# Another order of the engines where the projections pass into the attention units, with a multiply moved to POOL

## The chip, the cores and the metric

The kernel runs on all 8 cores of one Trainium2 chip. Each core computes four of the 32 sequences on its own; the cores don't talk to each other. The time is device microseconds (us) of the slowest core. A core has TensorE (PE: matrix products and transposes), VectorE (DVE), ScalarE (ACT), GpSimd (POOL) and SyncE (SP, which here only issues DMAs). Each engine works through its own list of instructions in order, and the lists are tied to each other by semaphores.

## The reference

The input x holds 32 sequences of 32 tokens with 512 features. Four layers are added to it one after the other: a low-rank adapter (L0), a chosen 512x512 matrix (L1), a matrix with a chosen low-rank part (L2), and attention over a paged cache (L3). All four pick by index and sequence.

```python
x = x + L0(x); x = x + L1(x); x = x + L2(x)
q, k, v = x @ Wq.T, x @ Wk.T, x @ Wv.T           # 32 heads of q, 8 of k and v, 128 wide
q, k = rmsnorm(q) * q_norm_w, rmsnorm(k) * k_norm_w   # over the 128 of each head
q, k = rope(q, pos), rope(k, pos)                # pos = cache length + token
k_all = concat(k_cache[block_table], k)          # 512 cached keys and 32 new ones
v_all = concat(v_cache[block_table], v)
p = softmax(q @ k_all.T * 128 ** -0.5 + mask)    # cached keys beyond the length are masked
x = x + (p @ v_all) @ Wo.T
```

Four heads of q share one head of k and v. All is float32.

## The kernel before, in words

A core has T = 128 tokens, which fill the 128 partitions. After L0 to L2 (up to 34 us or so) come the **projections**: 12 blocks of 512 columns, 1 MB of weights each, in the order two of K, two of V, eight of Q (`project`, blocks 0 to 11). SP loads them; blocks 4 to 7 have homes of their own (`w_more`), the others share a ring of four (`w_in`). Each K and Q block n (n = 0, 1 are K, 2 to 9 are Q) goes through a chain:

- ScalarE squares its four heads out of PSUM (`square`, L465) and takes a first inverse root by logarithm and exponential (`first_root`, L473 and L476).
- DVE's `rotate` adds a constant to the sums (L694, a tensor_scalar on 128x4) and multiplies the block by the cosine and the sine tables (L697, twice, into `r_cos` and `r_sin`); `root` refines the inverse root by one Newton step (L705, L708, L713, on 128x4).
- The two halves are added crosswise (`add_halves`, L279 and L280): on DVE inside `root` for n < 4, on POOL for the others.
- DVE's `scale_rotated` multiplies by the inverse root and by the square root of 128 into `r_out` (L727). For n < 8 it calls `root` first.
- TensorE's `turn_qk` transposes the four heads (L953) in the middle of a later projection; ScalarE rounds the result to a high part (`store_qk`), DVE takes the low part (`split_q_low`).

Then come 32 **units**, one for each sequence and head of k: `turn_k` transposes the cached keys (L972), ScalarE and DVE split them (`split_k_high`, L498, and `split_k_low`, L790), POOL copies the new keys beside them (`place_new_keys`, L374 and L375), `scores` makes six products, DVE's `reduce` scales, masks and takes the minimum (L749, into `sm` and `sm_min`), ScalarE's `exponentials` follows (L505), DVE's `normalise` divides by the sum (L759, L765, L766), `turn_p` transposes the probabilities (L999), ScalarE copies them (`copy_pt`), and `values` multiplies them with the cached values. Every four units the new values are added, and ScalarE and DVE split the result (`o_high`, L526, and `o_low`). The **output** blocks come last.

Nothing plans this at run time: the order on every engine is written out by hand. The passage, where the last projections, the last Q blocks and the first units interleave, is the part written line by line. TensorE's order there is `turn_k(0)`, project 10, `scores(0)`, `turn_k(1)`, project 11 with `turn_k(2)` inside, `scores(1)`, `turn_p(0)`, `scores(2)`, `turn_k(3)`, `turn_k(4)`, `values(0)`, then the loop over units from 3 on with `turn_qk(8)` behind `scores(3)` and `turn_qk(9)` behind `scores(6)`.

POOL also issues the gathers of cached keys and values by indirect DMA (L341). A gather stands in POOL's order, so it leaves when what is ahead of it is done. The keys of sequence 0 come in two halves, each behind a wait for a weight block, which spaces the traffic; those of sequence 1 and 3 share memory with the second weight buffers.

`stat[:, p]` with p = n % 2 holds the sums and roots of a block, and `r_cos`, `r_sin` and `r_out` have two places as well; the semaphore `rn_done` counts the multiplies into `r_out`, and `kn_placed` the units whose new keys are in place.

Of the kernel before, what the change touches and what calls it, by code (L numbers as in the profile page):

```python
# [15 lines left out]
ALU = mybir.AluOpType  # L16
# [61 lines left out]
def build(nc, a, out):  # L78
    with ExitStack() as ctx:
# [149 lines left out]
        def heads(ap):  # L229
            return ap.rearrange("p (h d) -> p h d", h=REP)  # L230
# [108 lines left out]
        def _(pool):  # L339
# [15 lines left out]
            def gather_values(b):  # L355
                gather(v_buf[b % 2][:].rearrange("p c n -> p (c n)"), a["v_rows"], kv_idx[:, b:b + 1], v_in[b])

            def split_high_ahead(c):

                q, part = c // KC, c % KC  # L360
                if c == 0:

                    pool.wait_ge(kt_done, HK)
                if part == 0:
                    pool.wait_ge(*block_ready(NPRO + q))
                nc.gpsimd.tensor_copy(w_hi[:, q % 2, chunk(part)], w_in[:, (NPRO + q) % WRING, chunk(part)]).then_inc(w_hi_pool, 1)
# [13 lines left out]
            pool.wait_ge(idx_ready, 3)  # L380
            for h, m in enumerate((KB + VB, KB + VB + 2)):

                pool.wait_ge(*block_ready(m))
                gather(k_buf[0][:, 2 * h:2 * h + 2].rearrange("p c n -> p (c n)"), a["k_pairs"], k0_idx[:, h:h + 1], k_in[0])
# [3 lines left out]
            for n in range(4, KB + QB):  # L388
                pool.wait_ge(roped, n + 1)
                add_halves(nc.gpsimd, n)  # L390
                if n == 6:
                    gather_values(0)
                elif n == 7:

                    pool.wait_ge(proj_done, 2 * WRING)
                    gather_keys(1)
                elif n == 8:
                    place_new_keys(2)
                    place_new_keys(3)
            place_new_keys(4)  # L400
            gather_values(1)
            for s in range(5, UNITS):
# [10 lines left out]
                place_new_keys(s)  # L413
                if s == 6:
                    pool.wait_ge(rn_done, KB + QB)
# [17 lines left out]
        def _(act):  # L433
# [124 lines left out]
            split_k_high(2)  # L558
            square(9)
            exponentials(1)  # L560
            copy_pt(0)
            split_k_high(3)
            first_root(9)
            exponentials(2)
            for s in range(3, DEEP):
                split_k_high(s + 1)
                if s == 3:
                    store_qk(8)
                elif s == 6:
                    store_qk(9)  # L570
                copy_pt(s - 2)
                if s - 2 == GROUP - 1:
                    copy_new(0)
                if s - 3 == GROUP - 1:
                    o_high(0)
                exponentials(s)
            split_k_high(DEEP + 1)
# [20 lines left out]
        def _(dve):  # L598
# [78 lines left out]
            for n in range(2):  # L677
                for h in range(2):
                    cols = slice(HALF * h, HALF * (h + 1))
                    nc.vector.tensor_tensor(rope_c[:, n, cols], cos_t[:], norm_w[:, n, cols], ALU.mult)  # L680
                    ins = nc.vector.scalar_tensor_tensor(rope_s[:, n, cols], sin_t[:], 1.0 - 2.0 * h,
                                                         norm_w[:, n, cols], ALU.mult, ALU.mult)
# [7 lines left out]
            def rotate(n):  # L690
                m, p = qk_block(n), n % 2
                st = stat[:, p]
                dve.wait_ge(sq_done, REP * (n + 1))
                nc.vector.tensor_scalar(st[:, SUM], st[:, SQ], HD * EPS, None, ALU.add).then_inc(sum_done, 1)  # L694
                for dst, tab in ((r_cos, rope_c), (r_sin, rope_s)):
# [20 lines left out]
            def scale_rotated(n):  # L716

                p = n % 2
                st = stat[:, p]
                if n < KB + QB - 2:  # L720
                    root(n)
                dve.wait_ge(summed, n + 1)
                dve.wait_ge(rstd_done, n + 1)
                if n >= 2:

                    dve.wait_ge(qk_turned, n - 1)
                nc.vector.scalar_tensor_tensor(  # L727
                    heads(r_out[:, p]), heads(r_cos[:, p]), HD ** 0.5, st[:, RSTD].unsqueeze(2).to_broadcast([P, REP, HD]),
                    ALU.mult, ALU.mult).then_inc(rn_done, 1)

# [76 lines left out]
            for n in range(4, 7):  # L807
                rotate(n)
                split_q_low(n - 1)
                scale_rotated(n)  # L810
            rotate(7)
            split_k_low(0)
            split_q_low(6)
            scale_rotated(7)
            reduce(0)
# [9 lines left out]
            split_k_low(3)  # L825
            scale_rotated(8)
            normalise(1)
            for s in range(3, UNITS + 3):
# [8 lines left out]
                if s >= DEEP and s + 2 < UNITS:  # L837
                    split_k_low(s + 2)
                if s == 5:
                    scale_rotated(9)  # L840
                elif s == 6:
                    split_q_low(9)
# [13 lines left out]
        def _(pe):  # L856
# [201 lines left out]
            scores(1)  # L1058
            turn_p(0)
            scores(2)  # L1060
            turn_k(3)
            turn_k(4)
            values(0)
            for s in range(3, UNITS):
                scores(s)
                if s >= DEEP and s + 2 < UNITS:
                    turn_k(s + 2)
                if s == 3:
                    turn_qk(8)
                elif s == 6:  # L1070
                    turn_qk(9)
# [83 lines left out]
```

## Time and profile before

| what | us |
|---|---|
| median of 3 runs (lowest, highest) | 201.48 (200.87, 201.54) |
| the profiled execution | 201.86 |
| its span, slowest core (core 5) | 200.1 |
| spans of the 8 cores | 197.4 to 200.1 |
| busy on core 5: PE, DVE, ACT, POOL | 179.1, 129.9, 110.5, 58.9 |

The span runs from the first to the last instruction of a core; the device time is longer by what lies around it. In the rows, a number that begins a line of a timeline is the start in us from the span's start, and the next one the duration. A bracket at the end gives the time that the engine stood idle before the instruction, and who released it. An instruction that waits for access to memory on its own engine shows a longer duration, not a bracket. Ends of matrix products are modelled, and products overlap: four transposes listed as 0.60 take 0.44 of TensorE's time. The granted TensorE clock is 0.997 to 1.000 of full speed on all cores.

### The profile page before, as it was taken

What the parts mean: (1) busy time and instruction counts of PE and PEld (TensorE: products, weight loads), DVE (VectorE), ACT (ScalarE), POOL (GpSimd) and SP (SyncE); (2) the same over time, 40 slices, a digit from 0 to 9 for tenths busy, and PEclk for the clock granted to TensorE, in tenths of its full rate; (3) what the DMA queues carried; (4) which work ended last, traced back from release to release, by engine and by line L of the source; (5) the groups of instructions that cost most, each with busy time, mean ns of one, the idle gap of its engine ahead of it and who ended that gap; (6) DMA issues with size and microseconds to landing.
All of it is one profiled execution on the core that took longest, in us unless ns stands there. A gap on an engine that the chain in (4) does not pass through costs nothing.

```text
span 200.1 us, 3409 instructions; the slowest of 8 cores (197.4 to 200.1 us)
## 1 busy us (share of the span) xinstructions
PE 179.1 (90%) x1132; PEld 147.1 (74%) x1132; DVE 129.9 (65%) x349; ACT 110.5 (55%) x291; POOL 58.9 (29%) x118
## 2 busy tenths in 40 slices
PE   2530989999998999899999999999999999999993
PEld 2430248444443456589989999999999999999993
DVE  2053024191399789999888887979788786057770
ACT  2006010352456577788677677767877666258751
POOL 3780000001113244470311453441456540002220
PEclk9999999999999999999999999999999999999999
DMA  6999899999999928999798899608425924006601
GB/s 72 288 321 327 229 313 310 324 308 347 318 324 328 360 106 246 264 356 240 270 313 282 285 324 211 242 0 276 175 72 170 367 54 183 0 3 208 211 0 52
DMA packets 7856, 45.41 MB, mean 227 GB/s; under 512 B 1152, under 2 KB 2688, under 8 KB 4000
## 3 DMA queue, kind: packets, MB, share of 16 engines
q1 hardware_dynamic: 5504, 24.13, 37.6%
q0 software_dynamic: 2192, 20.97, 32.9%
q8 instruction: 9, 0.15, 0.3%
q10 hardware_dynamic: 144, 0.10, 0.2%
q14 instruction: 7, 0.06, 0.1%
HBM read 44.41 MB, written 0.26 MB: 223 GB/s over the span
## 4 chain that ended last, share of the span: by engine, by line
PE 52%; DVE 2%; ACT 1%; issue 1%; POOL 1%; ACTq 0%
PE ps L858 39%; PE ps L999 6%; PE ps L972 5%; DVE sm L749 1%; PE ps L1006 0%; DVE k_lo L790 0%; POOL r_cos L279 0%; ACT pr L505 0%; POOL r_cos L280 0%; DVE r_out L727 0%; DVE r_sin L697 0%; DVE r_cos L697 0%; ACT k_hi L498 0%; PE ps L953 0%; ACT r_out L595 0%
## 5 line engine op out<-in xcount | busy, mean ns | idle before, releaser
L858 PE MATMUL ps<-pt,v_buf 128*128 128x128 f32 x256 | 33.8, 275 | 0.0
L858 PEld LDWEIGHTS ps<-pt,v_buf 128*128 128x128 f32 x256 | 31.2, 192 | 0.0
L858 PE MATMUL ps<-w_in,x_t 128*128 128x512 f32 x64 | 29.1, 594 | 0.9 <-DMA w_in<-in_l_w 0.9
L505 ACT ACTIVATE pr<-sm,sm_min 128x544 f32<-128x544 f32 x32 | 24.0, 749 | 5.3 <-DVE sm_min L749 5.2
L498 ACT CAST k_hi<-ps 128x512 fp32r<-128x512 f32 x32 | 18.6, 584 | 13.3 <-PE ps L972 13.3
L273 POOL TENSOR_TENSOR w_lo<-w_in,w_hi 128x512 fp32r<-128x512 f32 x11 | 14.5, 1322 | 38.5 <-ACT w_hi L537 27.8
L749 DVE CUSTOM_DVE_ANT_0 sm<-ps,mask 128x544 f32<-128x544 f32 x32 | 23.1, 721 | 2.8 <-issue 1.9
L790 DVE TENSOR_TENSOR k_lo<-ps,k_hi 128x512 fp32r<-128x512 f32 x32 | 22.0, 689 | 3.9 <-ACT k_hi L498 3.9
L465 ACT ACTIVATE sq_out<-ps 128x128 f32<-128x128 f32 x40 | 11.1, 277 | 22.8 <-PE ps L858 21.8
L858 PE MATMUL ps<-k_hi,qo_hi 128*128 128x288 f32 x64 | 21.7, 338 | 1.6 <-DVE sm_min L749 1.5
L858 PEld LDWEIGHTS ps<-w_in,x_t 128*128 128x128 f32 x64 | 11.5, 190 | 12.7 <-issue 11.0
L514 ACT COPY pt<-ps 128x512 f32<-128x512 f32 x32 | 18.2, 570 | 3.4 <-PE ps L999 3.4
L999 PE MATMUL ps<-consts_sb,pr 128*128 128x128 f32 x128 | 19.4, 274 | 0.0
L972 PE MATMUL ps<-consts_sb,k_buf 128*128 128x128 f32 x128 | 19.0, 272 | 0.0
L858 PE MATMUL ps<-k_hi,qo_lo 128*128 128x288 f32 x64 | 18.4, 287 | 0.0
L858 PE MATMUL ps<-k_lo,qo_hi 128*128 128x288 f32 x64 | 18.3, 287 | 0.0
L766 DVE TENSOR_SCALAR pr<-pr,row_inv 128x512 f32<-128x512 f32 x32 | 15.9, 496 | 0.0
L972 PEld LDWEIGHTS ps<-consts_sb,k_buf 128*128 128x128 f32 x128 | 14.7, 140 | 1.1 <-DVE k_lo L790 0.6
L273 DVE TENSOR_TENSOR w_lo<-w_in,w_hi 128x512 fp32r<-128x512 f32 x21 | 13.4, 693 | 2.9 <-ACT w_hi L537 2.9
L999 PEld LDWEIGHTS ps<-consts_sb,pr 128*128 128x128 f32 x128 | 14.7, 141 | 0.6 <-DVE pr L766 0.2
L537 ACT CAST w_hi<-w_in 128x512 fp32r<-128x512 f32 x24 | 13.1, 617 | 3.5 <-PE ps L858 3.5
L858 PE MATMUL ps<-w_more,x_t 128*128 128x512 f32 x32 | 14.4, 592 | 0.0
(106 smaller groups left out, 335.0 us busy)
## 6 DMA issues: line engine op xcount, KB each, us to landing
w_in<-in_l_w SPq DMA_DIRECT2D x16, 1024.0 KB, 11.4
w_more<-in_l_w SPq DMA_DIRECT2D x4, 1024.0 KB, 22.5
w<-in_l_w SPq DMA_DIRECT2D x1, 1024.0 KB, 8.2
v_new<-v_tok SPq DMA_DIRECT2D x16, 32.0 KB, 10.0
w2a<-in_l_a SPq DMA_DIRECT2D x1, 320.0 KB, 6.6
x_t<-in_x_t SPq DMA_DIRECT2D x1, 256.0 KB, 4.5
w0b<-in_l_b SPq DMA_DIRECT2D x1, 256.0 KB, 5.5
w0a<-in_l_a SPq DMA_DIRECT2D x1, 256.0 KB, 6.0
```

The costliest lines, as they stand in the source:

```text
L273: ops.tensor_tensor(w_lo[:, q % 2, chunk(part)], w_in[:, (NPRO + q) % WRING, chunk(part)], w_hi[:, q % 2, chunk(part)].bitcast(F32), ALU.s ...
L465: nc.scalar.activation(sq_out[:], ps[:, PROJ[m], tile(h)], ACT.Square, accum_out=stat[:, n % 2, SQ, h:h + 1]).then_inc(sq_done, 1)
L498: nc.scalar.copy(k_hi[:, s % 2, 0:L], ps[:, KT_BANK[s]]).then_inc(k_hi_done, 1)
L505: nc.scalar.activation(pr[:, s % 2, 0:KEYS], sm[:, s % 2], ACT.Exp, bias=sm_min[:, s % 2:s % 2 + 1], scale=-1.0, accum_out=row_sum[:, s % ...
L514: nc.scalar.copy(pt[:, s % 2], ps[:, PT_A]).then_inc(pt_copied, 1)
L537: nc.scalar.copy(w_hi[:, q % 2, chunk(part)], w_in[:, m % WRING, chunk(part)]).then_inc(w_hi_done, 1)
L749: nc.vector.tensor_tensor_reduce(out=sm[:, p], in0=ps[:, 0:2].rearrange("p b n -> p (b n)")[:, SC:SC + KEYS], in1=mask[:, b % 2], scale=-S ...
L766: nc.vector.tensor_scalar(pr[:, p, 0:L], pr[:, p, 0:L], row_inv[:, p:p + 1], None, ALU.mult).then_inc(p_normed, 1)
L790: nc.vector.tensor_tensor(k_lo[:, s % 2, 0:L], ps[:, KT_BANK[s]], k_hi[:, s % 2, 0:L].bitcast(F32), ALU.subtract).then_inc(k_lo_done, 1)
L858: return nc.tensor.matmul(o, lhsT, rhs, start=start, stop=stop)
L972: ins = nc.tensor.transpose(ps[:, KT_BANK[s], tile(c)], k_buf[b][:, c, tile(k)], ident)
L999: ins = nc.tensor.transpose(ps[:, PT_A, tile(c)], pr[:, s % 2, tile(c)], ident)
```

## The change

- POOL gets a `scale_rotated` of its own for n = 4 to 9, a tensor_tensor multiply with the inverse root spread over the 128 elements of a head; DVE keeps the one for n < 4. It stands behind POOL's `add_halves(n)` for n = 4 to 7, behind `place_new_keys(3)` for n = 8, and between `place_new_keys(5)` and `place_new_keys(6)` for n = 9.
- The square root of 128 moves into the cosine and sine tables, so the multiply has two operands.
- DVE calls `root(n)` directly behind `rotate(n)` for n = 4 to 6, and behind `split_k_low(0)` for n = 7; `rotate(n)` waits, for n of 6 and more, until POOL has multiplied block n - 2.
- The two gathers of sequence 0's keys wait for blocks 6 and 7 in place of 4 and 6; the gather of its values stands behind block 5 in place of 6.
- TensorE: `turn_k(3)` moves ahead of `scores(2)`; then come `values(0)`, `turn_k(4)`, and `turn_qk(8)` ahead of `scores(3)`.
- ScalarE: `copy_pt(0)` ahead of `exponentials(1)`, `split_k_high(4)` ahead of `exponentials(2)`, `store_qk(8)` right behind it, `first_root(9)` one unit later, and `o_high(0)` behind `exponentials(6)` in place of ahead of it.

```diff
+            def scale_rotated(n):            # POOL
+                pool.wait_ge(summed, n + 1)
+                pool.wait_ge(rstd_done, n + 1)
+                pool.wait_ge(qk_turned, n - 1)
+                nc.gpsimd.tensor_tensor(
+                    heads(r_out[:, n % 2]), heads(r_cos[:, n % 2]),
+                    stat[:, n % 2, RSTD].unsqueeze(2).to_broadcast([P, REP, HD]), ALU.mult).then_inc(rn_done, 1)
...
-            for h, m in enumerate((KB + VB, KB + VB + 2)):
+            for h, m in enumerate((6, 7)):
...
                 add_halves(nc.gpsimd, n)
-                if n == 6:
+                if n < 8:
+                    scale_rotated(n)
+                if n == 5:
                     gather_values(0)
...
                     place_new_keys(3)
+                    scale_rotated(8)
...
                 place_new_keys(s)
-                if s == 6:
+                if s == 5:
+                    scale_rotated(9)
+                elif s == 6:
...
+            copy_pt(0)                       # ScalarE
             exponentials(1)
-            copy_pt(0)
             split_k_high(3)
-            first_root(9)
+            split_k_high(4)
             exponentials(2)
+            store_qk(8)
             for s in range(3, DEEP):
-                split_k_high(s + 1)
-                if s == 3:
-                    store_qk(8)
+                if s > 3:
+                    split_k_high(s + 1)
+                if s == 4:
+                    first_root(9)
...
                 copy_pt(s - 2)
                 if s - 2 == GROUP - 1:
                     copy_new(0)
+                exponentials(s)
                 if s - 3 == GROUP - 1:
                     o_high(0)
-                exponentials(s)
...
                 dve.wait_ge(sq_done, REP * (n + 1))      # DVE, rotate
+                if n >= 6:
+                    dve.wait_ge(rn_done, n - 1)
...
             for n in range(4, 7):
                 rotate(n)
+                root(n)
                 split_q_low(n - 1)
-                scale_rotated(n)
             rotate(7)
             split_k_low(0)
+            root(7)
             split_q_low(6)
-            scale_rotated(7)
...
-            scale_rotated(8)
             normalise(1)
...
             turn_p(0)                        # TensorE
+            turn_k(3)
             scores(2)
-            turn_k(3)
+            values(0)
             turn_k(4)
-            values(0)
+            turn_qk(8)
             for s in range(3, UNITS):
                 scores(s)
                 if s >= DEEP and s + 2 < UNITS:
                     turn_k(s + 2)
-                if s == 3:
-                    turn_qk(8)
-                elif s == 6:
+                if s == 6:
                     turn_qk(9)
```

## Rows read from the trace of the kernel before

**Rows 1.** Spans and granted clock of the cores.
```profile
core 1: 200.0 us, clock 1.000
...
core 5: 200.1 us, clock 0.998
```
**Rows 2.** Windows, core 1: length, busy PE, PEld, DVE, ACT, POOL, clock, DMA share, GB/s.
```profile
83.00:106.00 23.00, 21.43 (x178) 20.37 (x177) 21.36 (x60) 17.61 (x45) 6.87 (x20) 1.00 0.88 294
106.00:150.00 44.00, 44.00 (x388) 44.00 (x387) 35.97 (x101) 32.47 (x73) 17.00 (x46) 1.00 0.62 205
```
**Rows 3.** Waits of PE, core 5: us in total, times, longest.
```profile
PE ps L858 <- DMA w_in<-in_l_w: 0.9, 1, 0.9
```
**Rows 4.** Timeline of PE, core 1: start, duration, instruction, [idle before, releaser].
```profile
66.64 0.66 PE L953 MATMUL ps<-consts_sb,r_out 128*128 128x128 f32 x4 [0.27 <-DVE r_out L727]
...
70.57 0.60 PE L953 MATMUL ps<-consts_sb,r_out 128*128 128x128 f32 x4
71.01 1.88 PE L858 MATMUL ps<-w_in,x_t 128*128 128x512 f32 x4
...
84.76 0.37 PE L858 MATMUL ps<-k_hi,qo_hi 128*128 128x288 f32 x1 [0.86 <-DVE sm_min L749]
...
87.58 0.40 PE L858 MATMUL ps<-k_hi,qo_hi 128*128 128x288 f32 x1
...
90.26 0.37 PE L858 MATMUL ps<-k_hi,qo_hi 128*128 128x288 f32 x1 [0.24 <-DVE sm_min L749]
...
95.05 0.60 PE L972 MATMUL ps<-consts_sb,k_buf 128*128 128x128 f32 x4
...
102.43 0.37 PE L858 MATMUL ps<-k_hi,qo_hi 128*128 128x288 f32 x1 [0.40 <-DVE sm_min L749]
```
**Rows 5.** Timeline of POOL, core 1.
```profile
50.80 0.95 POOL L341 DMA_INDIRECT k_buf<-in_k_pairs,k_idx  x1 [4.44 <-DMA w_more<-in_l_w]
...
64.19 0.72 POOL L279 TENSOR_TENSOR r_cos<-r_cos,r_sin 128x256 f32<-128x256 f32 x1 [3.09 <-DVE r_sin L697]
64.87 0.72 POOL L280 TENSOR_TENSOR r_cos<-r_cos,r_sin 128x256 f32<-128x256 f32 x1
...
80.58 0.73 POOL L279 TENSOR_TENSOR r_cos<-r_cos,r_sin 128x256 f32<-128x256 f32 x1 [2.08 <-DVE r_sin L697]
81.26 0.77 POOL L280 TENSOR_TENSOR r_cos<-r_cos,r_sin 128x256 f32<-128x256 f32 x1
```
**Rows 6.** Windows, core 1, where the weights are in.
```profile
72.00:74.00 2.00, 2.00 (x9) 1.02 (x8) 1.84 (x6) 1.01 (x6) 1.76 (x3) 1.00 0.03 8
```
**Rows 7.** Timeline of DVE, core 1.
```profile
64.96 0.65 DVE L708 TENSOR_TENSOR stat<-stat 128x4 f32<-128x4 f32 x1
...
65.90 0.69 DVE L727 SCALAR_TENSOR_TENSOR r_out<-r_cos,stat 128x512 f32<-128x512 f32 x1
66.50 0.16 DVE L694 TENSOR_SCALAR stat<-stat 128x4 f32<-128x4 f32 x1
...
67.17 0.68 DVE L697 TENSOR_TENSOR r_sin<-ps,rope_s 128x512 f32<-128x512 f32 x1
...
81.01 0.16 DVE L759 RECIPROCAL row_inv<-row_sum 128x1 f32<-128x1 f32 x1
...
81.35 0.96 DVE L766 TENSOR_SCALAR pr<-pr,row_inv 128x512 f32<-128x512 f32 x1
...
88.39 0.48 DVE L766 TENSOR_SCALAR pr<-pr,row_inv 128x512 f32<-128x512 f32 x1
...
93.74 0.16 DVE L713 SCALAR_TENSOR_TENSOR stat<-stat 128x4 f32<-128x4 f32 x1
```
**Rows 8.** Timeline of POOL, core 5: the 128x512 subtract with two SBUF inputs.
```profile
141.92 1.28 POOL L273 TENSOR_TENSOR w_lo<-w_in,w_hi 128x512 fp32r<-128x512 f32 x1 [2.23 <-issue]
...
182.42 1.43 POOL L273 TENSOR_TENSOR w_lo<-w_in,w_hi 128x512 fp32r<-128x512 f32 x1 [19.38 <-ACT w_hi L537]
```
**Rows 9.** Timeline of ACT, core 1.
```profile
99.12 0.59 ACT L526 CAST qo_hi<-ps 128x512 fp32r<-128x512 f32 x1 [1.16 <-PE ps L858]
```

More of the change, by code:

```diff
@@ L679, in _ @@
                     cols = slice(HALF * h, HALF * (h + 1))
-                    nc.vector.tensor_tensor(rope_c[:, n, cols], cos_t[:], norm_w[:, n, cols], ALU.mult)
-                    ins = nc.vector.scalar_tensor_tensor(rope_s[:, n, cols], sin_t[:], 1.0 - 2.0 * h,
+                    nc.vector.scalar_tensor_tensor(rope_c[:, n, cols], cos_t[:], HD ** 0.5,
+                                                   norm_w[:, n, cols], ALU.mult, ALU.mult)
+                    ins = nc.vector.scalar_tensor_tensor(rope_s[:, n, cols], sin_t[:], (1.0 - 2.0 * h) * HD ** 0.5,
                                                          norm_w[:, n, cols], ALU.mult, ALU.mult)
@@ L719, in scale_rotated @@
                 st = stat[:, p]
-                if n < KB + QB - 2:
-                    root(n)
+                root(n)
                 dve.wait_ge(summed, n + 1)
@@ L726, in scale_rotated @@
                     dve.wait_ge(qk_turned, n - 1)
-                nc.vector.scalar_tensor_tensor(
-                    heads(r_out[:, p]), heads(r_cos[:, p]), HD ** 0.5, st[:, RSTD].unsqueeze(2).to_broadcast([P, REP, HD]),
-                    ALU.mult, ALU.mult).then_inc(rn_done, 1)
+                nc.vector.tensor_tensor(
+                    heads(r_out[:, p]), heads(r_cos[:, p]), st[:, RSTD].unsqueeze(2).to_broadcast([P, REP, HD]),
+                    ALU.mult).then_inc(rn_done, 1)
             def start_sequence(b):
@@ L808, in _ @@
                 rotate(n)
+                root(n)
                 split_q_low(n - 1)
-                scale_rotated(n)
             rotate(7)
             split_k_low(0)
+            root(7)
             split_q_low(6)
-            scale_rotated(7)
             reduce(0)
@@ L838, in _ @@
                     split_k_low(s + 2)
-                if s == 5:
-                    scale_rotated(9)
-                elif s == 6:
+                if s == 6:
                     split_q_low(9)
@@ L1067, in _ @@
                     turn_k(s + 2)
-                if s == 3:
-                    turn_qk(8)
-                elif s == 6:
+                if s == 6:
                     turn_qk(9)
```

## The prediction, made before the changed kernel was run

> **What bounds the kernel now.** I read four views in this order. The spans of the cores come first: core 5 is the slowest with 200.1 us, core 1 stands at 200.0 [rows 1], so the time is that of whichever core is unlucky, and a gain must be had on all of them. Then the windows of core 1: between 83 and 106 us TensorE works 21.43 of 23 us, and from 106 to 150 all 44 of 44 [rows 2]. What the passage to the units loses or wins is thus carried to the end one for one; nothing behind it can take it up. Third, who waits for whom: core 5 waits 0.9 us for a weight block [rows 3], core 1 for none. Core 5 loses by that block what it was ahead of core 1, so I walk through core 1, which has no such wait and is what stays when the block comes in time. Fourth, its timelines, engine by engine: they give the order and the gaps. The holes of TensorE there are 0.27 us before `turn_qk(4)`, 0.86 before `scores(2)`, 0.24 before `scores(4)` and 0.40 before `scores(8)`, the three last for `sm_min` of `reduce` (L749) [rows 4]: 1.8 us, a little more with the handoffs around them. That is the most that the edit of the order can win on core 1.
>
> **Gathers.** K of sequence 0 goes out when blocks 6 and 7 have landed, not 4 and 6: the first half leaves POOL when the second did, at 50.80 [rows 5]. Blocks 6 to 8 then have the DMA to themselves for longer; core 5's 0.9 us [rows 3] should go. The bytes are the same, and by 72 to 74 the DMA is at 0.03 [rows 6], while `turn_k(0)` stands half a projection (1.72) behind 71.01 [rows 4], at 72.73 before and later now: K is there. The values of sequence 0 leave behind block 5's multiply, near 71.3, into that empty stretch. Price: 0 on core 1; the slowest core gains the 0.1 us by which core 5 stands above core 1 [rows 1].
>
> **The multiply on POOL, blocks 4 and 5.** Before, POOL adds the halves from 64.19 to 65.59 (0.72 each, 1.40 for the pair) [rows 5], DVE multiplies at 65.90 for 0.69, ends at 66.59 [rows 7], and TensorE starts `turn_qk(4)` 0.05 later, 0.27 late [rows 4]. POOL has no multiply of this shape yet. Its nearest row is the 128x512 subtract with two SBUF inputs, 1.28 us, in the tail 1.43 [rows 8]; DVE's 0.69 [rows 7] is the bound below, and 1.43 with as much again in waiting for the shared access, 2.9, the one above. I take 1.28. The root's last steps fall in behind the adds: L708, which started at 64.96, lasted 0.65 and ended at 65.61, just as the add did, where elsewhere such a step takes 0.16 [rows 7]. So moving `root` ahead of `split_q_low` buys nothing here: two of its three steps wait for the two adds. POOL multiplies from about 65.75 to 67.03, and `turn_qk(4)` starts at 67.08: **+0.44 us**.
>
> Block 5: `rotate(5)` begins with L694, a tensor_scalar on 128x4 in SBUF, ready at about 66.35, inside POOL's multiply. Does it wait? There is no row of L694 beside a POOL operation. The nearest is L766, a tensor_scalar on SBUF too: 0.96 beside the add of 81.26, 0.48 without [rows 5, 7]. Against that, L759, a reciprocal on 128x1, kept its 0.16 just ahead of that add, inside the one before it [rows 5, 7]. I take the wait (the same kind of operation), and keep none as the other end. Then L694 starts at 67.0, the halves are ready 1.35 later, as from 66.50 to 67.85 [rows 7], POOL adds until 69.8, multiplies until 71.26, and `turn_qk(5)`, due at 70.57 plus 0.44, starts at 71.31: **+0.74** against before [rows 4]. Without that wait it stays at +0.44. Blocks 6 and 7 have more work of TensorE ahead of them (`turn_k(0)`, `scores(0)`, `turn_k(1)`); by the same steps the results come at 75.6 and 79.8 against dues of 75.6 and 80.7: +0. DVE is rid of 0.60 (its pitch) per block here, but TensorE, not DVE, sets this pace. The new wait of `rotate(6)` and later on the multiply two blocks back costs nothing: that multiply is done 3 us ahead. K of sequence 1 leaves behind block 7's multiply, near 80 and not 78; unit 8, its first user, is 18 us off.
>
> The Trainium skill (SBUF — State Buffer, Who interferes with whom) says that a VectorE tensor_scalar in its two-port mode and any GpSimd instruction exclude one another for the whole instruction, whichever came second. L766's 0.96 agrees; no row shows it for four elements. By that rule the multiplies stop L694 as I took it; without it the sum is that of the first rival.
>
> **The passage.** DVE works 21.36 of the 23 us here [rows 2], and its chain keeps TensorE's +0.74, rounded to +0.72, up to `reduce(1)`; `scores(2)` starts at 84.76 + 0.72 = 85.48 [rows 4]. But `turn_k(3)` now stands ahead of it, inside the wait: it needs `split_k_low(2)`, done near 84.7, and takes 0.44 (70.57 to 71.01 [rows 4]). So 0.44 comes back. `rotate(9)` meets POOL's multiply of block 8 (about 84.63 to 85.91, behind `place_new_keys(3)`): 0.58 lost. Then `turn_qk(8)` sits ahead of `scores(3)` (another 0.44 in a shadow). `reduce(2)` and `split_k_low(3)` end near 88.5: `scores(3)` at 88.6 with one transpose group more done than at 87.58 before, which is **+0.58** [rows 4]. DVE loses its own multiply (0.60) before `normalise(1)`, `split_k_low(4)` and `reduce(3)`: `scores(4)` at 90.6 against 90.26, **+0.35** [rows 4].
>
> Block 9: root(9) ended at 93.90 (93.74 + 0.16 [rows 7]); now 94.25. POOL multiplies until 95.62, and only behind it places the new keys of unit 6 (0.36). `scores(6)` waits for these: 96.1, where TensorE would be free at 95.05 + 0.44 = 95.49 before [rows 4] and 95.85 now: **+0.58**. This is a new wait, put in by the multiply's place in POOL's queue; behind it there stand `gather_keys(2)`, which goes out as it did, and the new keys of unit 7, needed 3 us later.
>
> Unit 8: before, ScalarE put the 0.59 us of `o_high(0)` at 99.12 [rows 9] ahead of exponentials(6), and k's split and `reduce(7)` came behind both, which is the hole before 102.43: 0.40 waited [rows 4], 0.56 from the end of the products ahead of it. With the exponentials first, `o_high`, `o_low`, the split and `reduce(7)` follow one another and end near 102.2; TensorE comes at 102.43 - 0.56 + 0.58 = 102.45. The hole closes: **+0.02**. From there on TensorE had no hole [rows 2] and gets none.
>
> The factor HD**0.5 moves into the tables; DVE's four table products become another form of the same size, ahead of the first projection's end: 0.
>
> **Sum.** Core 1: +0.02; with the 0.1 of core 5, -0.1 on a span of 200.1. The profiled execution took 201.86, 1.8 above its span, and stands 0.38 above the median of the runs, 201.48. I add the -0.1 to that median: **201.4 us**, no change (the measurement can't tell less than 0.5%, 1.0 us, from none). With POOL at 1.43 each of four multiplies on the path (4, 5, 8, 9) costs 0.15 more: +0.6, 202.0. As much below for handoffs that I have too long: its own range is 200.8 to 202.0.
>
> **Rivals.**
> *L694 does not wait* (four elements slip in, as L759 did). Then +0.44 stays +0.44 after block 5, `rotate(9)` loses nothing, `scores(3)` comes at -0.40, `scores(6)` at -0.20 and `scores(8)` at -0.76; with the 0.1, -0.86: 200.6. For it: L759. Against: L766.
> *Slower: the multiply is longer than the subtract.* Its second input is a scalar of each head, read 128 times over, and nothing shows POOL doing that; it also waits for DVE's operations as these wait for it. The place is the four multiplies on the path. Each 0.1 us more costs 0.4. At 1.6 it is 4 x 0.32 = +1.3, 202.7; it decides from about 1.55 on, where the 1.0 us is passed. For it: L766 shows that both engines pay. Against: the subtract kept 1.28 in eight rows like the one shown.
> *All the holes close*, because the lateness of blocks 4 and 5 is less than I make it (POOL starts while the root still runs, or the adds come sooner) and unit 6's keys do not wait: then the 0.86, 0.24 and 0.56 go and 0.44 stays: -1.2, with the 0.1 200.2. For it: each moved step lies at one of the holes. Against: the chain of adds, root and multiply is in series by the waits in the code.
> *It does not do what it says*: the gathers leave the wait on block 8. Only cores with that wait are concerned: 201.5, inside the forecast.
>
> **How the numbers follow.** The forecast 0.45, no wait of L694 0.25, the longer multiply 0.18, all holes closed 0.12. Faster by over 0.5%: 0.02 of the first, 0.12 of the second (its -0.86 lies at the bound), 0.12 of the last: 0.26. Slower: 0.03 and 0.15: 0.18. The same: 0.56. The range takes the forecast's own, the first rival and the near halves of the two others: 200.0 to 202.5.
>
> **What would show it.** Right: `turn_qk(4)` and `turn_qk(5)` with waits for POOL's r_out of 0.7 and 0.3 us; L694 of blocks 5 and 9 longer than 0.5; POOL's multiply at 1.28; `scores(2)` with a wait of 0.3 or less behind `turn_k(3)`; `scores(6)` waiting for POOL's k_lo; no hole before `scores(8)`; no w_in wait on any core. Wrong: L694 at 0.16 beside a multiply, a multiply of 1.5 or more, or a new wait for k_buf at `turn_k(0)`.

## The result, and the profile after

The changed kernel took 199.98 us, the median of 9 runs (199.43 to 201.03), against 201.30 for the kernel before in the same batch: a ratio of 0.9942, with a 95% interval from 0.9924 to 0.9960. That is 1.2 us, 0.58%, and so just over the bound of 0.5% below which I would have said "no change". I had forecast 201.4, no change. 199.98 lies 0.02 us below the lower end of the range, 200.0; taken as a ratio, 0.9942 of the 201.48 that the forecast started from, it is 200.3 and just inside. In some executions of before and of several experiments a part of the cores ran slower and the time passed 220 us; these count in the medians given here and below, but not in the ratios.

One measure is used in all that follows, because it is steadier than the whole time. The first product of the projection starts between 31.6 and 34.7 us, and differs from core to core by what lies ahead of it: TensorE waits 9.82 us for the chosen matrices of an earlier layer (`w_exp`) on core 1 of before, and 6.83 on core 1 of after. From there to the end of the core's span the cores of one kernel agree within 0.2 us, most within 0.1, where they wait for no DMA. I call this time **the stretch**; each kernel's comes from the eight cores of one profiled execution. For core 1 of before it is 200.0 - 34.56 = 165.44 us, by this row of TensorE's timeline and [rows 1]:

```profile
34.56 13.90 PE L858 MATMUL ps<-w_in,x_t 128*128 128x512 f32 x32
```

Cores 2, 4 and 5 of before waited for a weight block and stand at 165.67 to 166.14. After, all eight cores have 164.33 to 164.38: 1.1 us less than core 1 had. The spans of two cores of after, and the page's head:

```profile
core 1: 196.9 us, clock 1.000
...
core 4: 198.5 us, clock 1.000
```
```profile
span 198.5 us, 3413 instructions; the slowest of 8 cores (196.9 to 198.5 us)
...
PE 179.2 (90%) x1132; PEld 147.1 (74%) x1132; DVE 128.3 (65%) x343; ACT 110.2 (56%) x291; POOL 65.0 (33%) x124
```

The windows of core 4 of after, cut as [rows 2] were but 0.4 us earlier, as its projection starts 0.41 us sooner (columns as there):

```profile
82.60:105.60 23.00, 22.57 (x191) 21.62 (x190) 21.10 (x60) 18.16 (x47) 9.04 (x24) 1.00 0.88 283
105.60:149.60 44.00, 44.00 (x389) 44.00 (x388) 36.32 (x101) 32.21 (x72) 17.45 (x45) 1.00 0.63 205
```

In the 23 us of the passage TensorE now works 22.57 us, where it worked 21.43 [rows 2]: 1.14 us of idle time are gone, and that is the gain. Behind it TensorE is full, as it was. The waits of TensorE on core 4 of after (engine, line, awaited; us in total, times, longest), the three that fall into the stretch up to the passage:

```profile
PE ps L969 <- POOL r_out L363: 0.5, 1, 0.5
...
PE ps L969 <- DVE r_out L746: 0.2, 1, 0.2
PE ps L874 <- issue: 0.2, 1, 0.2
```

There is no wait for `w_in` on any core [rows 3], and the waits for `sm_min` [rows 4] are gone, but for 0.2 us ahead of `scores(4)`, which this core's answer puts under "issue" and that of five others under `sm_min`. TensorE's timeline on core 4 of after, the rows that answer to [rows 4] (lines have moved: L953 is now L969, L858 is L874, L972 is L988):

```profile
34.15 13.90 PE L874 MATMUL ps<-w_in,x_t 128*128 128x512 f32 x32
...
66.42 0.66 PE L969 MATMUL ps<-consts_sb,r_out 128*128 128x128 f32 x4 [0.46 <-POOL r_out L363]
...
70.34 0.62 PE L969 MATMUL ps<-consts_sb,r_out 128*128 128x128 f32 x4
...
84.27 0.37 PE L874 MATMUL ps<-k_hi,qo_hi 128*128 128x288 f32 x1
...
87.19 0.40 PE L874 MATMUL ps<-k_hi,qo_hi 128*128 128x288 f32 x1
...
89.25 0.37 PE L874 MATMUL ps<-k_hi,qo_hi 128*128 128x288 f32 x1 [0.19 <-issue]
...
94.09 0.60 PE L988 MATMUL ps<-consts_sb,k_buf 128*128 128x128 f32 x4
94.52 0.37 PE L874 MATMUL ps<-k_hi,qo_hi 128*128 128x288 f32 x1
...
100.90 0.37 PE L874 MATMUL ps<-k_hi,qo_hi 128*128 128x288 f32 x1
```

In this order they are the first product, `turn_qk(4)`, `turn_qk(5)`, `scores` of 2, 3 and 4, `turn_k(6)`, and `scores` of 6 and 8. For `scores(6)` of before my sum took 95.05 + 0.44 = 95.49; its row on core 1 starts 0.08 earlier, so that the +0.58 of the prediction is +0.66 against it:

```profile
95.41 0.38 PE L858 MATMUL ps<-k_hi,qo_hi 128*128 128x288 f32 x1
```

Less the 34.15 of the first product the starts stand against [rows 4], less 34.56, as follows. The last column is the experiment `e3_two_full`, told below, on its core 0.

| start of | before, us into the stretch | forecast | after | e3_two_full |
|---|---|---|---|---|
| turn_qk(4) | 32.08 | +0.44 | +0.19 | +0.41 |
| turn_qk(5) | 36.01 | +0.74 | +0.18 | +0.60 |
| scores(2) | 50.20 | +0.72 | -0.08 | +0.38 |
| scores(3) | 53.02 | +0.58 | +0.02 | +0.71 |
| scores(4) | 55.70 | +0.35 | -0.60 | +0.10 |
| scores(6) | 60.85 | +0.66 | -0.48 | +0.45 |
| scores(8) | 67.87 | +0.02 | -1.12 | -0.20 |
| end | 165.44 | +0.02 | -1.09 | -0.17 |

The forecast is too late in every row: by 0.25 us in the first, by 0.8 at `scores(2)`, by 0.56 at `scores(3)`, and by 1.1 from `scores(6)` on. Here is POOL on core 4 of after: the second of the two adds of block 4, then the multiplies of blocks 4, 8 and 9.

```profile
64.44 0.73 POOL L280 TENSOR_TENSOR r_cos<-r_cos,r_sin 128x256 f32<-128x256 f32 x1
65.32 1.04 POOL L363 TENSOR_TENSOR r_out<-r_cos,stat 128x512 f32<-128x512 f32 x1 [0.15 <-POOL r_cos L280]
...
83.63 1.04 POOL L363 TENSOR_TENSOR r_out<-r_cos,stat 128x512 f32<-128x512 f32 x1
...
93.08 1.04 POOL L363 TENSOR_TENSOR r_out<-r_cos,stat 128x512 f32<-128x512 f32 x1 [3.61 <-issue]
94.06 0.21 POOL L383 CAST k_hi<-kn_hi 128x32 fp32r<-128x32 f32 x1
94.21 0.21 POOL L384 CAST k_lo<-kn_lo 128x32 fp32r<-128x32 f32 x1
```

All six multiplies last 1040 to 1043 ns. I had taken 1.28 us from the subtract of [rows 8].

### The profile page after: what moved, and what is told of

Same layout as the page of the kernel before. It is cut to its first block, busy times and chain, and to the rows that moved or that the text cites. A ratio compares the mean times of both kernels' runs of the same rounds, so it can differ in the third digit from the quotient of the medians.

```text
span 198.5 us, 3413 instructions; the slowest of 8 cores (196.9 to 198.5 us)
## 1 busy us (share of the span) xinstructions
PE 179.2 (90%) x1132; PEld 147.1 (74%) x1132; DVE 128.3 (65%) x343; ACT 110.2 (56%) x291; POOL 65.0 (33%) x124
## 4 chain that ended last, share of the span: by engine, by line
PE 64%; DVE 3%; POOL 1%; issue 0%; ACT 0%; ACTq 0%; DVEq 0%
PE ps L874 48%; PE ps L1015 7%; PE ps L988 7%; PE ps L969 1%; DVE r_sin L717 1%; POOL r_out L363 1%; PE ps L1022 0%; DVE stat L728 0%; POOL r_cos L280 0%; DVE r_out L746 0%; DVE r_cos L717 0%; DVE sm L768 0%; DVE k_lo L809 0%; DVE qo_lo L797 0%; ACT r_out L611 0%
## 5 line engine op out<-in xcount | busy, mean ns | idle before, releaser
L874 PE MATMUL ps<-pt,v_buf 128*128 128x128 f32 x256 | 33.8, 275 | 0.0
L874 PEld LDWEIGHTS ps<-pt,v_buf 128*128 128x128 f32 x256 | 31.2, 192 | 0.0
L874 PE MATMUL ps<-w_in,x_t 128*128 128x512 f32 x64 | 29.0, 592 | 0.0
L479 ACT ACTIVATE sq_out<-ps 128x128 f32<-128x128 f32 x40 | 11.1, 278 | 22.8 <-PE ps L874 21.8
L874 PE MATMUL ps<-k_hi,qo_hi 128*128 128x288 f32 x64 | 21.7, 339 | 0.4 <-issue 0.2
L874 PEld LDWEIGHTS ps<-w_in,x_t 128*128 128x128 f32 x64 | 11.5, 190 | 11.5 <-issue 11.5
L988 PE MATMUL ps<-consts_sb,k_buf 128*128 128x128 f32 x128 | 19.2, 273 | 0.0
L874 PE MATMUL ps<-k_hi,qo_lo 128*128 128x288 f32 x64 | 18.3, 287 | 0.0
L874 PE MATMUL ps<-k_lo,qo_hi 128*128 128x288 f32 x64 | 18.3, 286 | 0.0
L988 PEld LDWEIGHTS ps<-consts_sb,k_buf 128*128 128x128 f32 x128 | 14.7, 140 | 1.1 <-issue 0.8
L383 POOL CAST k_hi<-kn_hi 128x32 fp32r<-128x32 f32 x32 | 7.2, 224 | 22.1 <-PE ps L874 13.8
```

Source lines behind the costliest of these rows:

```text
L479: nc.scalar.activation(sq_out[:], ps[:, PROJ[m], tile(h)], ACT.Square, accum_out=stat[:, n % 2, SQ, h:h + 1]).then_inc(sq_done, 1)
L874: return nc.tensor.matmul(o, lhsT, rhs, start=start, stop=stop)
L988: ins = nc.tensor.transpose(ps[:, KT_BANK[s], tile(c)], k_buf[b][:, c, tile(k)], ident)
```

## The experiments

Two theories fitted this. Mine: the multiply's length is the whole error, and everything else in the sum holds. The rival: the sum is off in several places (the order won more than I gave it, the gathers matter on every core), and the shorter multiply is only one of them. All times are medians, ratios are to the kernel before on the same chip, with 95% intervals.

| run | what | us | ratio | stretch, us |
|---|---|---|---|---|
| (before) | | 201.3 to 201.4 | 1 | 165.44 to 165.51, with the block wait up to 166.14 |
| (after) | | 199.98 | 0.9942 [0.9924, 0.9960] | 164.33 to 164.38 |
| e1_gathers_only | before, gathers of after | 201.10 | 0.9995 [0.9978, 1.0012] | 165.42 to 165.55 |
| e3_two_full | after, multiply with two full inputs | 200.98 | 0.9995 [0.9977, 1.0013] | 165.25 to 165.44 |
| e4_on_dve | after, all multiplies on DVE | 200.97 | 0.9974 [0.9955, 0.9993] | 164.97 to 165.04 |
| e5_pool_only | after, PE and ACT in the old order | 200.98 | 0.9988 [0.9974, 1.0003] | 165.12 to 165.26 |
| e2_gathers_back | after, both gathers as before | 200.74 | 0.9974 [0.9952, 0.9995] | 164.32 to 164.39, three cores to 164.95 |
| e10_keys_back | after, K's gathers as before | 200.22 | 0.9947 [0.9933, 0.9962] | 164.33 to 164.53 |
| e6_sum_last | after, small add behind the products | 199.90 | 0.9930 [0.9911, 0.9949] | 164.05 to 164.16 |
| e7_last_two_on_pool | after, blocks 4 to 7 on DVE | 199.78 | 0.9919 [0.9897, 0.9942] | 164.09 to 164.19 |
| e8_rotate4_first | after, rotate(4) earlier | 199.63 | 0.9928 [0.9903, 0.9952] | 163.99 to 164.17 |
| e9_two_holes | e8, and block 9 as in e6 | 199.15 | 0.9911 [0.9896, 0.9927] | 163.60 to 163.75 |
| e11_three | e9 and e7 together | 199.87 | 0.9931 [0.9918, 0.9944] | 163.62 to 163.76 |

### The multiply's length: e3_two_full

```
                 nc.gpsimd.tensor_tensor(
                     heads(r_out[:, n % 2]), heads(r_cos[:, n % 2]),
-                    stat[:, n % 2, RSTD].unsqueeze(2).to_broadcast([P, REP, HD]), ALU.mult).then_inc(rn_done, 1)
+                    heads(r_sin[:, n % 2]), ALU.mult).then_inc(rn_done, 1)
```

> The changed kernel, but POOL's multiply takes its second operand from a full 128x512 tensor (the sine products) in place of the inverse root of each head; the values it makes are therefore not the reference's. Theory 1 (the term that I mis-sized is the length of the multiply: 1.04 us by the trace of the changed kernel, 1.28 in my sum): the multiply takes 1.28 to 1.43 us, the waits at turn_qk(4) and turn_qk(5) come at 0.7 and 0.3, and the stretch from the first projection to the end goes from 164.35 to 165.2 to 165.5, about the time of the kernel before. Rival 2 (the gain is that of the order and of a freer VectorE, whatever the multiply takes): the stretch stays at 164.4 to 164.6.

The multiply's rows by tile on core 0 of this run (min/median/max in ns), then the waits that I had forecast, in the timelines of TensorE and POOL:

```profile
L363 POOL TENSOR_TENSOR r_out<-r_cos,r_sin x6: 1266/1274/1283, 64.4 to 92.8; 128x512 f32<-128x512 f32 x6
```
```profile
33.23 13.90 PE L874 MATMUL ps<-w_in,x_t 128*128 128x512 f32 x32
...
65.72 0.66 PE L969 MATMUL ps<-consts_sb,r_out 128*128 128x128 f32 x4 [0.69 <-POOL r_out L363]
...
93.85 0.60 PE L988 MATMUL ps<-consts_sb,k_buf 128*128 128x128 f32 x4
94.53 0.37 PE L874 MATMUL ps<-k_hi,qo_hi 128*128 128x288 f32 x1
```
```profile
92.85 1.28 POOL L363 TENSOR_TENSOR r_out<-r_cos,r_sin 128x512 f32<-128x512 f32 x1 [3.62 <-issue]
...
94.22 0.21 POOL L384 CAST k_lo<-kn_lo 128x32 fp32r<-128x32 f32 x1
```

With two full inputs the multiply takes the subtract's time, 1.27 us, and nearly the whole gain is gone: the stretch is back at 165.3, 0.17 under before on this core. The table's last two columns stand 0.22, 0.42, 0.46, 0.69, 0.70, 0.93, 0.92 and 0.92 us apart: a step of about 0.23 for each of the multiplies of blocks 4, 5, 8 and 9, the difference of 1.27 and 1.04. The wait of 0.69 at `turn_qk(4)` is the 0.7 that the prediction named. The one at unit 6 is there too. In before `scores(6)` starts 0.36 behind the transposes of `turn_k(6)` (95.05 and 95.41); here it starts 0.68 behind them (93.85 and 94.53), 0.10 after POOL's k_lo ends at 94.43, so POOL's keys hold it up by 0.32. In the changed kernel k_lo ends at 94.42 and `scores(6)` starts at 94.52, again 0.10 later and 0.43 behind `turn_k(6)` (94.09): the wait is there as well, but costs 0.07. With the duration that I had put in, the sum comes out to 0.2 us at the end and to 0.35 at every row. So the length of the multiply is 0.92 us of an error of 1.11; to the rival there is left what remains, 0.19 at the end.

### The order and the move apart: e4_on_dve and e5_pool_only

e4 keeps every other order and the gathers, and lets DVE multiply again:

```
             for n in range(4, 7):
                 rotate(n)
-                root(n)
                 split_q_low(n - 1)
+                scale_rotated(n)
...
             split_k_low(3)
+            scale_rotated(8)
             normalise(1)
...
-                if n < 8:
-                    scale_rotated(n)
...
-                    scale_rotated(8)
...
-                if s == 5:
-                    scale_rotated(9)
-                elif s == 6:
+                if s == 6:
```

> The changed kernel with the multiply of blocks 4 to 9 back on VectorE, at the places of the kernel before; orders of TensorE and ScalarE and the gathers stay as changed. Theory (the order alone fills the hole before scores(8) and half of that before scores(2), but turn_qk(8), now ahead of scores(3), waits for VectorE's multiply): stretch 164.7 to 165.0, that is half of the gain. Rival a, the order needs the move to POOL: 165.3 or more. Rival b, the move is worth nothing: 164.4 or less, since blocks 4 and 5 come 0.2 us sooner.

Measured: 164.97 to 165.04, the upper end of what the theory had: the order alone gives 0.46. What holds it there is `turn_qk(8)`, which now stands ahead of `scores(3)` and finds DVE's multiply not done. TensorE's timeline, core 0:

```profile
85.92 0.66 PE L965 MATMUL ps<-consts_sb,r_out 128*128 128x128 f32 x4 [0.91 <-DVE r_out L739]
```

e5 leaves the multiply on POOL and puts TensorE and ScalarE back into the old order of the passage:

```
             turn_p(0)
-            turn_k(3)
             scores(2)
-            values(0)
+            turn_k(3)
             turn_k(4)
-            turn_qk(8)
+            values(0)
...
+                if s == 3:
+                    turn_qk(8)
+                elif s == 6:
...
-                exponentials(s)
                 if s - 3 == GROUP - 1:
                     o_high(0)
+                exponentials(s)
```

> The changed kernel with the orders of TensorE and ScalarE of the kernel before: the multiply on POOL, VectorE's order and the gathers stay as changed. Theory: 0.2 us lost at block 4, VectorE's two multiplies of blocks 8 and 9 gone from its full stretch, the hole before scores(8) still there: stretch 164.8 to 165.1. Rival: without the other order the move only costs, 165.5 or more. Rival: the move is all of the gain, 164.4.

Measured: 165.12 to 165.26, 0.28 under before and a little above what I expected. Two of the three holes of [rows 4] for `sm_min` are back; before `scores(4)` there is none. TensorE's timeline, core 0, `scores(2)` and `scores(8)`:

```profile
83.19 0.37 PE L872 MATMUL ps<-k_hi,qo_hi 128*128 128x288 f32 x1 [0.59 <-DVE sm_min L766]
...
100.63 0.37 PE L872 MATMUL ps<-k_hi,qo_hi 128*128 128x288 f32 x1 [0.38 <-DVE sm_min L766]
```

Order alone 0.46, move alone 0.28, together 1.10: 0.36 us come only with both. The order fills holes with `turn_qk(8)`, and that fills one only if block 8 is ready, which POOL sees to.

### The gathers: e1_gathers_only, e2_gathers_back, e10_keys_back

e1 is before with the gathers of after:

```
-            for h, m in enumerate((KB + VB, KB + VB + 2)):
+            for h, m in enumerate((6, 7)):
...
-                if n == 6:
+                if n == 5:
                     gather_values(0)
```

> The kernel before with the two edits of the gathers alone. I read each run by the stretch from the first projection product to the end of a core: 165.45 us on every core of the kernel before that doesn't wait for weight block 8 (165.67 to 166.14 on the three that do), 164.33 to 164.38 on all cores of the changed kernel. My theory: the gathers only take away the waits on block 8, so all cores stand at 165.45, and the time falls by 0 to 0.3 us. Rival: the gathers are worth half of the gain or more, then the time falls by 0.6 us and the stretch is below 165.2.

The wait for block 8 is gone on every core, all stand at 165.42 to 165.55, and the time does not change by anything that can be measured. By the landings in the traces the block arrives 28.0 to 30.9 us into the stretch in before and 21.8 to 23.7 in e1; TensorE needs it at 30.1. e2 takes both edits out of the changed kernel again:

```
-            for h, m in enumerate((6, 7)):
+            for h, m in enumerate((KB + VB, KB + VB + 2)):
...
-                if n == 5:
+                if n == 6:
                     gather_values(0)
```

> The changed kernel with the gathers of sequence 0 back at blocks 4 and 6 and its values behind block 6. Theory: on cores where block 8 comes in time the stretch from the first projection to the end stays at 164.35 us; on the early cores block 8 is late again by up to 0.9 us, of which the 0.2 by which the changed kernel comes later at turn_qk(4) hides a part; time within 0.3 us of the changed kernel's. Rival: the gathers matter on all cores, 164.8 or more everywhere.

The block's wait that I expected did not come: no core of this run shows one. The block lands 28.1 to 30.1 us into the stretch, later than the 20.5 to 23.2 of after, but just in time. Five cores stand as after; cores 3, 5 and 6 lose 0.2 to 0.6 us elsewhere. POOL's and TensorE's timelines on core 6: the values' gather, and `values(0)`.

```profile
74.32 1.00 POOL L341 DMA_INDIRECT v_buf<-in_v_rows,kv_idx  x1
```
```profile
85.68 1.16 PE L874 MATMUL ps<-pt,v_buf 128*128 128x128 f32 x8 [0.72 <-DMA v_buf<-in_v_rows,kv_idx]
```

Here the gather leaves behind the multiply of block 6, at 74.32, 40.47 us into the stretch; the values arrive 11.4 us later, when TensorE has already waited 0.72. In before it left at 39.10 into the stretch (73.66 on core 1), as POOL had no multiply to do, and `values(0)` started at 51.90 (86.46); in after `values(0)` is due at 50.94 (85.09 on core 4). The gather would be 1.4 later and its user 1.0 earlier. So the changed kernel needs the earlier place, behind block 5's multiply (70.40 on core 4, 36.25 into the stretch), and none of its cores waits for the values. e10 puts back only K's part, to tell the two edits apart:

```
-            for h, m in enumerate((6, 7)):
+            for h, m in enumerate((KB + VB, KB + VB + 2)):
```

> The changed kernel with only the keys of sequence 0 gathered at blocks 4 and 6 as before; its values stay behind block 5. With both put back, three cores waited 0.5 to 0.7 us for the values at values(0), and the time went up by a good 0.3%. Theory: the values are all of that, so no core waits for v_buf, the stretch is 164.3 to 164.4 on all cores but those that wait for block 8, and the time is that of the changed kernel within 0.3 us. Rival: the keys bring a part, waits for w_in of 0.3 us or more on the early cores and a ratio of 0.997.

No wait for `v_buf` or `w_in` on any core, and 164.33 to 164.53: the earlier gather of the values is what the new order needs, and the place of K's is worth nothing that shows here.

### What is still late: e6, e7, e8

The chain of core 4 goes from POOL's adds and multiplies into TensorE at block 4, and from `rotate(9)` into `scores(3)`. DVE's timeline on core 4 of after, the small add that opens `rotate` (before L694, now L714) for blocks 5, 6 and 9:

```profile
65.88 0.50 DVE L714 TENSOR_SCALAR stat<-stat 128x4 f32<-128x4 f32 x1
...
70.43 0.17 DVE L714 TENSOR_SCALAR stat<-stat 128x4 f32<-128x4 f32 x1 [0.75 <-ACT sq_out L479]
...
84.14 0.56 DVE L714 TENSOR_SCALAR stat<-stat 128x4 f32<-128x4 f32 x1
```

Free it takes 0.17. Where POOL multiplies (65.32 to 66.36 and 83.63 to 84.67) it takes 0.50 and 0.56 and ends 0.02 and 0.03 us behind the multiply. e6 moves it behind the two large products of `rotate`, where POOL is done:

```
-                nc.vector.tensor_scalar(st[:, SUM], st[:, SQ], HD * EPS, None, ALU.add).then_inc(sum_done, 1)
                 for dst, tab in ((r_cos, rope_c), (r_sin, rope_s)):
...
                 ins.then_inc(roped, 1)
+                nc.vector.tensor_scalar(st[:, SUM], st[:, SQ], HD * EPS, None, ALU.add).then_inc(sum_done, 1)
```

> The changed kernel with rotate's small add (L694 before, 128x4) behind the two products in place of ahead of them. By the theory that this add waits for POOL's multiply (0.50 us in block 5, 0.56 in block 9, against 0.17 alone), the products of block 9 start 0.4 us sooner, scores(3) comes 0.3 sooner (there TensorE had 0.31 us of idle time), and the stretch goes from 164.35 to 164.05. Rival: the add hides no more than its own 0.07 us, 164.25 to 164.4; or the wait turns up at the next operation with two SBUF inputs, the same.

From `scores(2)` to `scores(3)` it now takes 2.52 us and not 2.92: the 0.40 of L714 were on the path. But some 0.2 are lost ahead of `scores(2)` (50.31 into the stretch, after 50.12), since for blocks 4 to 7 the root starts later (`turn_qk(4)` at 32.40, after 32.27), so 164.1 comes out. DVE's row for block 9 on core 4:

```profile
83.97 0.16 DVE L718 TENSOR_SCALAR stat<-stat 128x4 f32<-128x4 f32 x1
```

e7 lets DVE multiply blocks 4 to 7, as before, and POOL only 8 and 9:

```
-                if n < 8:
-                    scale_rotated(n)
...
-                root(n)
+                if n < KB + QB - 2:
+                    root(n)
...
             for n in range(4, 7):
                 rotate(n)
-                root(n)
                 split_q_low(n - 1)
+                scale_rotated(n)
             rotate(7)
             split_k_low(0)
-            root(7)
             split_q_low(6)
+            scale_rotated(7)
```

> The changed kernel with the multiplies of blocks 4 to 7 back on VectorE at the places of the kernel before, blocks 8 and 9 on POOL. Theory: the four early moves cost 0.2 us at turn_qk(4) and give it back before scores(2), which VectorE's chain sets in either kernel: stretch 164.3 to 164.5, no change. Rival a: they cost, 164.15. Rival b: they are worth their share of VectorE's time (4 x 0.6 us), 164.9 or more.

Measured 164.09 to 164.19, 0.2 under after, where I had expected no gain: rival a was right. `turn_qk(4)` is back at 32.08, but the gain does not come by way of `scores(2)`, which starts at 50.19 on core 4 and in after at 50.12. It comes by POOL's multiply of block 8. POOL places the new keys of unit 3 ahead of it, for which it waits for TensorE, and that wait ends 0.2 us sooner. POOL's and DVE's timelines on core 4, whose first product starts at 34.00:

```profile
83.26 1.04 POOL L363 TENSOR_TENSOR r_out<-r_cos,stat 128x512 f32<-128x512 f32 x1
```
```profile
83.96 0.37 DVE L712 TENSOR_SCALAR stat<-stat 128x4 f32<-128x4 f32 x1
```

The multiply starts 49.26 into the stretch, after 49.48, and the small add of block 9 ends at 50.33, after 50.55. From `scores(2)` to `scores(3)` it takes 2.62 us, after 2.92. Moving the first four multiplies costs time in this order; moving the last two is what pays (165.0 in e4, 164.1 here).

e8 keeps them on POOL and takes their lateness away instead, with `rotate(4)` ahead of a split that nobody waits for yet:

```
-            split_q_low(2)
             for n in range(4, 7):
                 rotate(n)
+                if n == 4:
+                    split_q_low(2)
                 root(n)
```

> The changed kernel with rotate(4) ahead of split_q_low(2) on VectorE. The wait of turn_qk(4) for POOL's multiply is 0.46 us, and ahead of rotate(4) stands a split of 0.60 that turn_qk(4) doesn't need at once. Theory: the wait goes, everything up to scores(1) comes 0.45 us sooner, squares of block 8 too, so that VectorE's chain follows: stretch 163.9 to 164.0. Rival: VectorE's chain before scores(2) is bound by itself and takes it back, 164.25 to 164.4.

`turn_qk(4)` starts at 31.92, 0.35 sooner than after, and the stretch is 163.99 to 164.17, 0.3 less, a little above what I expected: about the whole of it arrives at the end.

### Both holes together: e9_two_holes and e11_three

e9 is e8 with the small add behind the products for block 9 alone, so that blocks 4 to 8 do not pay for it:

```
+                def add_eps():
+                    nc.vector.tensor_scalar(st[:, SUM], st[:, SQ], HD * EPS, None, ALU.add).then_inc(sum_done, 1)
+
+                if n < 9:
+                    add_eps()
                 for dst, tab in ((r_cos, rope_c), (r_sin, rope_s)):
...
                 ins.then_inc(roped, 1)
+                if n == 9:
+                    add_eps()
```

> The changed kernel with rotate(4) ahead of split_q_low(2), and with the small add behind the products in block 9 alone. The first took 0.25 us off the stretch; the second, done on all blocks, shortened the way from scores(2) to scores(3) from 2.92 to 2.52 us, and lost 0.17 before scores(2) in the earlier blocks, where it is left as it was here. Theory: the two holes are in series and add, stretch 163.6 to 163.75, time 1.8 us below the kernel before. Rival: one chain of VectorE stands behind both, 163.9 to 164.1.

199.15 us, 0.9911 [0.9896, 0.9927] of before, and 163.60 to 163.75: 0.7 us under the changed kernel, the 0.3 of e8 and the 0.4 of L714 added up. This version beats the kernel before in time. The changed kernel it beats in the stretch; the intervals of their ratios just overlap. TensorE on core 5: `turn_qk(4)` no longer waits, and the next hole is that of unit 4, 0.19 for POOL's new keys.

```profile
65.61 0.66 PE L976 MATMUL ps<-consts_sb,r_out 128*128 128x128 f32 x4
...
88.10 0.37 PE L881 MATMUL ps<-k_hi,qo_hi 128*128 128x288 f32 x1 [0.19 <-POOL k_lo L384]
```

e11 adds e7's edit to it:

> The same two edits, with the multiplies of blocks 4 to 7 on VectorE and those of 8 and 9 on POOL. Theory: with rotate(4) first no multiply of the early blocks is waited for on either engine, so the place of the four doesn't matter; 163.6 to 163.8. Rival: VectorE's 2.4 us more before scores(2) come back, 163.9 or more.

163.62 to 163.76, no different in the stretch. Its median, 199.87, lies 0.7 above e9's with overlapping intervals of the ratio, but the stretch is the same, so what differs lies outside it, where no edit of e11 stands. With blocks 4 to 7 no longer late it does not matter which engine multiplies them.

## Where the prediction was wrong, step by step

- **The step that failed is "I take 1.28"** for POOL's multiply. The row that I called nearest, the subtract [rows 8], has two full inputs of 512 elements; the multiply has one, and the other is four scalars a row, each read 128 times. It takes 1.04 us, not 1.28. The rival "the multiply is longer than the subtract" rested on this very difference and had its sign wrong; the bounds, 0.69 and 2.9, held it, but I gave no price to a multiply shorter than 1.28. Four multiplies on the path at 0.24 less each are 0.96, and I had reckoned "each 0.1 us more costs 0.4", which e3 bears out: 0.92 for 0.23. The miss at the end is 1.11; the other 0.19 are there in e3's last row too (-0.17 where I had +0.02) and were not taken apart, so their cause stays open.
- **The gathers** were right for the block: it lands some 7 us sooner, and e1 shows the wait gone and no gain. That the values leave sooner I had priced at 0; that without it they would have come too late I did not see. e2 and e10 show it.
- **The root's last steps behind the adds** came as described. DVE's and POOL's timelines of after: L728 and L733, twins of those of [rows 7], last 0.72 and 0.65 beside the adds, and the multiply starts 0.15 behind the second add.

```profile
63.78 0.72 DVE L728 TENSOR_TENSOR stat<-stat 128x4 f32<-128x4 f32 x1
64.54 0.65 DVE L733 SCALAR_TENSOR_TENSOR stat<-stat 128x4 f32<-128x4 f32 x1
```

- **L694 waits for the multiply**: right, 0.50 and 0.56 against 0.17. In e3, where the multiply takes 1.27 us, the same add takes 0.73 and 0.80 and again ends 0.02 behind it. The first rival, that it does not wait, is refuted, though the time that it named, 200.6, was nearer to the result than mine. The sentence that I drew from the Trainium skill (SBUF — State Buffer, Who interferes with whom), that a VectorE tensor_scalar in its two-port mode and a GpSimd instruction exclude one another for the whole instruction, agrees with these rows even for four elements.
- **Blocks 4 and 5**: the same chain, measured at +0.19 and +0.18. Block 5's lateness does not grow over block 4's: L714 ends at 66.38, 32.23 into the stretch, where I had 67.16 (32.60), and the multiply is 0.24 shorter: 0.6 us less together, of the 0.74 that I had. With 1.27 (e3) it does grow, by 0.19, where I had 0.30.
- **That DVE's chain keeps TensorE's +0.74 up to `reduce(1)`** missed too. From `turn_qk(5)` to `scores(2)` the +0.18 of after becomes -0.08, and the +0.60 of e3 becomes +0.38: this is the 0.34 by which e3 and the forecast differ at `scores(2)`, the largest of the errors besides the multiply. In e7, where DVE keeps the four multiplies, both rows stand where they stood before. That speaks for the time that DVE is rid of, but no run takes it apart.
- **scores(2) behind turn_k(3), turn_qk(8) ahead of scores(3)**: both fill the holes as described, and the exponentials ahead of `o_high` close the hole before `scores(8)`. ScalarE on core 4 of after has the exponentials at 96.95 and the conversion of `o_high`, formerly at 99.12 [rows 9], behind them:

```profile
96.95 0.76 ACT L519 ACTIVATE pr<-sm,sm_min 128x544 f32<-128x544 f32 x1
...
98.21 0.59 ACT L540 CAST qo_hi<-ps 128x512 fp32r<-128x512 f32 x1 [0.41 <-PE ps L874]
```

- **The new wait of scores(6) on POOL's new keys**: the place was right. I had 96.1 where TensorE is free at 95.85, 0.25; with 1.27 us it costs 0.32, with the real 1.04 only 0.07.
- **"All the holes close"**, the rival at 200.2 with a chance of 0.12, comes nearest to what happened: 164.35 against 165.44 is -1.09 where that rival had -1.2. Its condition was that the lateness of blocks 4 and 5 be less than I made it and that unit 6's keys do not wait. The first came true and the second but for 0.07, by a cause that I had not listed under it. That the sums come so near is in part chance: the rival let 0.44 of lateness stand, where 0.19 is measured, and closed the hole before `scores(4)`, of which 0.17 to 0.19 is left on every core.

Left open: why POOL is quicker with the spread operand. That the second input is read less often fits 1.04 against 1.27, but no run here looks into it.

## What to carry to other kernels

When an operation has no row of its own, take the nearest row and ask how its operands differ, in both directions: an operand spread over a row cost less here, and I had only allowed for more. Count how many times the unknown duration stands on the path before choosing it: at four times, a quarter of a microsecond made 0.92 of the 1.11 us that I missed by. And where two engines share what they do at the end of a chain, measure order and move apart and together; 0.36 of the 1.10 us came only from both.

## What the runs showed of the hardware that was not expected

- POOL's product of 128x512 float32 takes 1.04 us where the second operand is a scalar of each head, spread over 128 elements, and 1.27 where it is a full tensor. The Trainium skill (GPSIMD Engine Reference, Elementwise — side-by-side cycle accounting) puts an operation with two inputs at about 2.6 cycles an element; at the 1.2 GHz of the same page an estimate of 512 x 2.6 / 1.2 = 1.1 us. The rows lie on either side of it, by the kind of the second operand, and the measurement decides.
- A tensor_scalar of four elements a row on DVE, 0.17 us by itself, is held to the end of POOL's multiply: 0.50 and 0.56. On the path that cost 0.40 us, and moving one instruction behind two others won it back.
- The gather of the values, issued on POOL, arrived 11.4 us after its issue in e2 (74.32 to 85.68, core 6). The place of such an instruction in POOL's queue decided the start of a product 11 us later.
